# Moving a division by the softmax sums from ScalarE to VectorE in an attention kernel

### Which function is being tuned?

```python
xn = _layernorm(x)
x = x + attn(xn, Wq, Wkv, Wo) + ffn(xn, A_w, B_w, Wq_w, keys)

# attn: 32 query heads of 128, one shared key and value head
q = (xn @ Wq).reshape(b, s, 32, 128)
kv = xn @ Wkv
k, v = kv[..., :128], kv[..., 128:]
scores = einsum('bqhd,bkd->bhqk', q, k) * scale
attn = softmax(where(causal, scores + bias, -inf))     # ALiBi bias per head
out = einsum('bhqk,bkd->bqhd', attn, v).reshape(b, s, h) @ Wo

# ffn: 64 experts of rank 8, top 16 by a router
z = (xn @ A_w.T) gated by softmax of the top 16 scores
out = z @ B_w.T * 2
```

### Which lines change?

VectorE makes the multiply of a quad in one operation that reads all of psV and takes the four reciprocals through a broadcast operand, in place of four operations of ScalarE. `cs` now holds the contexts in the order in which the units came, and the transposes of `ct` write to the columns that belong to the tile. The semaphore `a_c` becomes `v_c`, in the same places.

```diff
             elif e[0] == "ct":
                 _, n, h = e
-                E.wait_ge(a_c, 2 * h + 2)
+                E.wait_ge(v_c, 2 * h + 2)
                 if n >= 2:
                     E.wait_ge(*taker[n - 2])
                 for j in range(NT):
-                    mm = E.transpose(psTb[n % 2][:, j * 128:(j + 1) * 128],
+                    mm = E.transpose(psTb[n % 2][:, TILES[j] * 128:(TILES[j] + 1) * 128],
                                      cs[h % 2][:, j * 128:(j + 1) * 128], ident[:, :])
                 mm.then_inc(p_t, 1)
...
                 if u % 4 == 0 and u:
-                    E.wait_ge(a_c, u // 4)
+                    E.wait_ge(v_c, u // 4)
...
                 E.reciprocal(c_rz4[q % 2], c_z4[q % 2]).then_inc(v_rz, 1)
+            elif e[0] == "cv":
+                q = e[1]
+                h, half = divmod(q, 2)
+                E.wait_ge(p_av, 4 * q + 4)
+                E.wait_ge(v_rz, q + 1)
+                if h >= 2:
+                    E.wait_ge(p_t, context_batch[h - 2] + 1)
+                o = half * 512
+                E.tensor_tensor(cs[h % 2][:, o:o + 512].rearrange("p (t d) -> p t d", d=HD),
+                                psV[:, :].rearrange("p (t d) -> p t d", d=HD),
+                                c_rz4[q % 2].rearrange("p (t o) -> p t o", o=1
+                                                       ).to_broadcast((128, 4, HD)),
+                                ALU.mult).then_inc(v_c, 1)
...
-            elif e[0] == "cv":
-                q = e[1]
-                h, half = divmod(q, 2)
-                E.wait_ge(p_av, 4 * q + 4)
-                E.wait_ge(v_rz, q + 1)
-                if h >= 2:
-                    E.wait_ge(p_t, context_batch[h - 2] + 1)
-                for j in range(4):
-                    o = TILES[half * 4 + j] * 128
-                    op = E.mul(cs[h % 2][:, o:o + 128], psV[:, j * 128:(j + 1) * 128],
-                               c_rz[4 * (q % 2) + j])
-                op.then_inc(a_c, 1)
```

More of the change, by code:

```diff
@@ L323, in build_program @@
     p_av = sem("p_av")
-    a_c = sem("a_c")
+    v_c = sem("v_c")
     p_g = sem("p_g")
@@ L502, in tensor_program @@
                     if k == 67:
-                        E.wait_ge(a_c, UNITS // 4 * (c + 1))
+                        E.wait_ge(v_c, UNITS // 4 * (c + 1))
                     last = half * 4 + 3 + c * NT
@@ L736, in vector_program @@
                 if q >= 2:
-                    E.wait_ge(a_c, q - 1)
+                    E.wait_ge(v_c, q - 1)
                 E.reciprocal(c_rz4[q % 2], c_z4[q % 2]).then_inc(v_rz, 1)
+            elif e[0] == "cv":
[11 more added lines that the diff above has]
+                                ALU.mult).then_inc(v_c, 1)
             elif e[0] == "S":
```

### What does the profiler show before the change?

The page is one execution under the profiler, slowest core; times in us unless marked ns, Lnnn a source line. Parts: engine busy times, 40 slices in busy tenths (PEclk is TensorE's granted clock), DMA queues, the critical chain, the costliest instruction groups (busy, mean ns, idle before and its releaser), DMA issues.

```text
span 3180.3 us, 69545 instructions; the slowest of 8 cores (3149.9 to 3180.3 us)
## 1 busy us (share of the span) xinstructions
PE 2939.1 (92%) x25536; PEld 2078.2 (65%) x25536; DVE 1656.3 (52%) x2145; ACT 1494.7 (47%) x2525; POOL 59.4 (2%) x116
## 2 busy tenths in 40 slices
PE   4899999999987898889999999999999989999999
PEld 3455555555476787779566666666666656888888
DVE  5366666666211111111499999999999971111111
ACT  4366666666301111111288888888888880000000
POOL 0000000000000000000000000000000000000000
PEclk8999999999998899899999999999999999999999
DMA  9222223223486666676311212112121115656563
GB/s 248 54 48 54 48 47 54 51 44 54 73 179 162 161 168 162 155 176 169 59 31 28 41 28 38 31 28 41 28 37 32 28 30 111 149 135 154 131 153 99
DMA packets 109940, 279.91 MB, mean 88 GB/s; under 512 B 12336, under 2 KB 78128, under 8 KB 94512
## 3 DMA queue, kind: packets, MB, share of 16 engines
q0 software_dynamic: 16016, 155.76, 27.1%
q1 hardware_dynamic: 56736, 86.14, 9.4%
q10 hardware_dynamic: 36864, 33.57, 3.1%
HBM read 397.61 MB, written 33.55 MB: 136 GB/s over the span
## 4 chain that ended last, share of the span: by engine, by line
PE 72%; DMA 9%; ACT 8%; DVE 5%; issue 4%; ACTq 0%; SPq 0%; DVEq 0%; POOLq 0%
PE psQ L508 25%; PE psS L590 23%; DMA wr<-x 7%; PE psV L560 7%; PE psS L525 6%; PE psT L534 5%; ACT R L814 3%; PE psS L593 3%; ACT QC L844 2%; PE psV L508 2%; DVE R L750 1%; DMA QC<-x 1%; DVE att L755 1%; ACT R L838 1%; PE psV L467 1%
## 5 line engine op out<-in xcount | busy, mean ns | idle before, releaser
L508 PE MATMUL psQ<-xnT,wr 128*128 128x512 bf16 x4480 | 1052.6, 379 | 41.7 <-DVE QC L726 18.2
L590 PE MATMUL psS<-R,QC 128*128 128x256 bf16 x8192 | 951.2, 275 | 3.6 <-DVE zgT L731 2.9
L590 PEld LDWEIGHTS psS<-R,QC 128*128 128x128 bf16 x8192 | 807.9, 99 | 104.1 <-issue 4.8
L750 DVE SCALAR_TENSOR_TENSOR R<-difsb,psS 128x1024 f32<-128x1024 f32 (+7 forms) x768 | 673.3, 904 | 255.3 <-PE psS L525 225.4
L508 PEld LDWEIGHTS psQ<-xnT,wr 128*128 128x128 bf16 x4480 | 412.5, 98 | 466.8 <-issue 57.0
L814 ACT COPY R<-psT 128x1024 bf16<-128x1024 bf16 (+7 forms) x768 | 563.8, 771 | 322.5 <-PE psT L534 320.1
L755 DVE TENSOR_REDUCE att<-R 128x1 f32<-128x256 f32 (+15 forms) x512 | 658.6, 1286 | 53.9 <-DVE R L750 1.4
L763 DVE TENSOR_TENSOR wr<-psS,wr 128x256 f32<-128x256 f32 x256 | 108.4, 424 | 959.8 <-PE psS L593 568.6
L826 ACT ACTIVATE R<-R,att 128x256 bf16<-128x256 f32 (+15 forms) x342 | 416.9, 1219 | 101.3 <-DVE att L755 100.9
L560 PEld LDWEIGHTS psV<-vS,R 128*128 128x128 bf16 x4352 | 268.9, 98 | 160.2 <-issue 111.1
L560 PE MATMUL psV<-vS,R 128*128 128x128 bf16 x4352 | 326.5, 219 | 34.1 <-ACT R L814 33.9
(11 more groups left out here) (75 smaller groups left out, 1032.5 us busy)
## 6 DMA issues: line engine op xcount, KB each, us to landing
wr<-wblk POOLq DMA_DIRECT2D x74, 1024.0 KB, 9.2
R<-wo POOLq DMA_DIRECT2D x32, 2304.0 KB, 16.4
wr<-x SPq DMA_DIRECT2D x256, 128.0 KB, 4.2
out<-wr ACTq DMA_DIRECT2D x256, 128.0 KB, 3.8
xnT<-x SPq DMA_DIRECT2D x103, 256.0 KB, 4.7
QC<-x SPq DMA_DIRECT2D x8, 2048.0 KB, 19.0
gT<-x SPq DMA_DIRECT2D x25, 256.0 KB, 4.2
difsb<-dif SPq DMA_DIRECT2D x2, 1088.0 KB, 9.7
```

Of the source, the lines that this page charges most:

```text
L508: mm = E.matmul(bank_of(g)[:, :], wslot[b % 2][:, kk, :], xn4[:, half * 4:half * 4 + 4, kk, :], start=(kk == 0), stop=(kk == NK - 1))
L590: E.matmul(ps, qc3[:, k, t * 128:(t + 1) * 128], wo_slot[f % 2][:, k, :], start=(k == 0), stop=False)
L750: E.scalar_tensor_tensor(sp[u % 2][:, off:off + w], dif[:, at:at + w], SLOPES[i // NT], psS[:, o:o + w], ALU.mult, ALU.add).then_inc(v_s, 1)
```

### What were the times without the change?

| what | us |
|---|---|
| time, median of 3 runs (lowest to highest) | 3179.14 (3178.26 to 3182.71) |
| the profiled execution's own time | 3181.88 |
| its span, slowest core (all: 3149.9 to 3180.3) | 3180.3 |
| TensorE matmul busy | 2939.1 (92%) |
| TensorE weight load busy | 2078.2 (65%) |
| VectorE busy | 1656.3 (52%) |
| ScalarE busy | 1494.7 (47%) |

### What was expected?

TensorE was taken as nearly full in both attention phases, VectorE also in the second: 41 us added, waits partly filled, 17 us for that phase, less 4 to 6 in the first: about +12, 3191 us, range 3172 to 3208.

### Did it help?

Change in run time: +1.9%.

| | before | after |
|---|---|---|
| time, median (lowest to highest), us | 3180.71 (3178.26 to 3182.71), 4 runs | 3243.28 (3231.68 to 3247.78), 4 runs |
| ratio | | 1.019, 95% interval 1.0166 to 1.0214 |
| span of the profiled execution, us | 3180.3 | 3230.1 (its own time 3231.68) |
| first attention phase, first to last reciprocal of `rz`, us | 671.5 | 685.9 |
| second attention phase, likewise, us | 1033.6 | 1073.4 |

The change makes the kernel 62.6 us slower by the medians. The profiled execution is the fastest of the four after, and its span is 49.8 us longer. The two attention phases are longer by 14.4 and 39.8 us; the rest of the span, between, ahead of and behind them, is 4.4 us shorter.

A forecast was written before the change was run, and what follows sets the result against it.

The forecast's parts named there:

- VectorE has almost nothing left in the second phase: Second attention phase, 1650 to 2610 us: VectorE busy 896 of 960 us, idle 64 us, beside TensorE's 916 and ScalarE's 822.
- The multiply costs 0.70 us of VectorE: Second attention phase: the new operation adds 0.70 us on each of 58 groups of four, 41 us more for VectorE.
- The waits for ScalarE's exponentials, 24.4 us, go: Second attention phase: VectorE's additions waited 24.4 us for exponentials, which come sooner once ScalarE is without the multiplies.
- Its pauses before the row maxima, 25 us, stay: Second attention phase: VectorE's pauses before its own dependent operations, about 3.0 us for each of eight widths, 25 us, remain.
- A third of VectorE's waits for other engines is left, 12 us: Second attention phase: of the additions' 37.9 us of waits a third, 12 us, is not filled; the stretch grows 15 us.
- In the first phase VectorE has room, so 4 to 6 us come back: First attention phase: VectorE has room and ScalarE copies sooner what TensorE waits for, giving 4 to 6 us back.
- ScalarE is relieved: Attention phases: ScalarE loses four multiplies per four units, 1.14 us together, so its exponentials and copies come sooner.
- The way to the other side: Second phase: VectorE's pauses overlap more, TensorE regains a quarter of 44 us; with first-phase gain 3165 us; faster: chance 0.14.

### Why was the prediction wrong?

The prediction said slower, and it was slower, but by +62.6 us where it said +12: 3243 us, outside its range of 3172 to 3208 us. The step that failed is how it priced waiting: it left 12 us of VectorE's waits in the second attention phase and gave nothing for what a later VectorE does to TensorE. The second phase grew by 39.8 us where 17 had been said, and the first by 14.4 us where 4 to 6 us were to come back. The main cause of the measured outcome is a late eviction. The new multiply stands in VectorE's queue one unit ahead of the operation that empties the single projection bank psQ. TensorE may not begin the next projection group before that; its contexts and scores queue behind, and VectorE in the end waits for those scores. With the eviction moved ahead of one row maximum, and nothing else changed, the kernel after took 3155 to 3169 us, and its attention phases were as long as those of the kernel before with the same move (656.8 and 1024.4 beside 658.7 and 1024.2 us). An added VectorE operation of 0.68 us per projection group, with the multiplies left on ScalarE, gave a ratio to the kernel before of 1.022 (1.0197 to 1.0242) ahead of the eviction and of 1.0031 (0.9999 to 1.0062) right behind it.

Point by point:

- **VectorE has almost nothing left in the second phase (896 of 960 us busy).** The number was right and the reading wrong. With the eviction early it was busy 871.7 of 900 us, 97%, beside 93% before. Part of the rest was waiting that could be filled.
- **The multiply costs 0.70 us of VectorE.** It took 692 ns and waited 0.17 us for the reciprocal. From the start of the reciprocal to that of the next addition it was 0.94 us, where it had been 0.12: 0.82 us per group, so 48 us for 58 groups of four units where 41 were said. A small part of the miss.
- **The waits for ScalarE's exponentials, 24.4 us, go.** They did, to zero.
- **Its pauses before the row maxima, 25 us, stay.** They did, 24.8 us.
- **A third of VectorE's waits for other engines is left, 12 us.** This step failed. The waits for scores grew instead, from 12.9 to 28.1 us. (9.0 us of waiting for the reciprocal came on top; they are part of the 0.82 us.) Per group of four units: +0.82 us of operation, -0.42 us of waiting for ScalarE, +0.28 us of waiting for scores (0.22 before, 0.50 after), 0.68 in all. The phase grew by 39.8 us over 63 intervals, 0.63 us each; the prediction had 17 us for it. Waits for another engine were taken as room to be filled at will. They were in part the return path of a ring: VectorE's eviction releases TensorE, whose scores release VectorE. In the second phase the eviction began 1.84 us (median) after the last matmul of its group before and 2.63 us after, and in both kernels the next group began 0.36 us after the eviction's end (once 0.39).
- **In the first phase VectorE has room, so 4 to 6 us come back.** This failed in its sign: +14.4 us. VectorE was busy 399 of 600 us there, but room on average doesn't bring an eviction forward. TensorE's waits for the eviction went from 10.9 to 28.7 us in 600 us.
- **ScalarE is relieved.** Yes, from 822 to 733 us busy of 960, but that did not bring TensorE forward. Its waits for TensorE's transposes grew from 118 to 228 us.
- **The way to the other side, 3165 us by overlap of VectorE's pauses and less waiting of TensorE for ScalarE.** The change did not take it. With the eviction moved the kernel after did come to 3155 to 3169 us, but the kernel before came as low by the same move, so that gain is the eviction's and not the multiply's.

The Trainium skill, "PSUM — Partial Sum Buffer", section "Engine vs sequencer instructions", says that the queues of ScalarE and VectorE are strict FIFO. The trace agrees: VectorE's eviction began at 2008.65 us, just as the row maximum queued ahead of it ended, though TensorE had finished with the bank at about 2006.5.

That the loss in the attention phases is the eviction's lateness is shown from both sides, by the move and by the added operation. Not shown is what makes the other three executions after 8 to 16 us longer than the profiled one; the phases above are those of the profiled one alone. When only ScalarE took the eviction, with the multiply left on VectorE, the kernel ran in 3122 to 3125 us. The second phase is 22 us shorter than with the early eviction on VectorE, which was 97% busy there; that VectorE's time limits the phase once the eviction is on time fits this, but no run shows it by itself.

### What carries over to other kernels?

Before an operation is added to an engine, list what that engine releases for others (banks, buffers) behind it in its queue, and who stands there; if a single buffer is among it, the price can be that of the delay and not of the busy time, as it was here. An engine's waits are free room only if nothing that it releases lies between the new operation and the wait. Let an eviction that another engine needs go ahead of work that nobody waits for yet: with that alone the time of the kernel before fell to 0.9917 of what it was (0.987 to 0.9964). And look at when the released engine starts, not only at its waits: here it started 0.36 us after every eviction in 900 us of the second phase of the kernel before, while the profile put only 0.4 us of waiting to the eviction.

### What did the runs show of the hardware?

The same eviction of 128x512 from PSUM to bf16 took 681 ns on VectorE (up to 693 in some stretches) and 596 ns on ScalarE. VectorE's multiply with a broadcast operand over the same shape took 692 ns, hardly more than with a constant. An operation of VectorE that waits by semaphore for the one right ahead of it left 0.17 us idle behind a reciprocal of four columns and 0.10 us behind an addition. TensorE's first matmul that waited for an eviction began 0.36 us after the eviction's end. The transposes cost the same in both orders of the columns that they write: the attention phases took 671.3 and 1033.7 us beside 671.5 and 1033.6.
